# DLRM tower: one-hot ids spread by TensorE into PSUM instead of broadcast by DMA

## What was changed

The ids of the nine tables come in as one small transfer on ScalarE's queue and are cast to floats. For each table, one product on TensorE (a selecting matrix `pick` with the ids) spreads that table's ids over all partitions of a PSUM bank, in the two banks that layer 1 uses later. ScalarE reads this bank first (distances for its own chunks, one for even tables, two for odd ones), then VectorE does, with one `tensor_tensor` compare for two or three chunks in place of one `tensor_scalar` for each chunk. Products of zeros, whose results nobody reads, fill TensorE's first waits and also write `gram_ps`, whose clearing on VectorE is gone. The diff:

```diff
@@ -135,12 +134,15 @@
...
         row_id = sb("row_id", [P, RPP])
-        minus_row_id = sb("minus_row_id", [P, 1])
+        minus_row_id = sb("minus_row_id", [P, RPP])
         one = sb("one", [P, 1])
...
         warm = sb("warm", [P, 512], BF16)
-        distance = sb("distance", [P, B])
-        ids_bc = sb("ids_bc", [P, NS, B], I32)
+        distance = sb("distance", [P, 2, B])
+        ids_i = sb("ids_i", [NS, B], I32)
+        ids_row = sb("ids_row", [NS, B], F32R)
+        table_gap = sb("table_gap", [NS, NS], I32)
+        pick = sb("pick", [NS, NS, P], F32R)
         raw = sb("raw", [P, RAW, RPP * D])
@@ -162,7 +164,7 @@
...
         weights_in = sem("weights_in")
-        ids_in = [sem(f"ids_in{j}") for j in range(NS)]
+        ids_in = sem("ids_in")
         raw_in = [sem(f"raw_in{i}") for i in range(RAW)]
@@ -172,7 +174,9 @@
...
         distance_ready = sem("distance_ready")
-        gram_cleared = sem("gram_cleared")
+        pick_ready = sem("pick_ready")
+        ids_row_ready = sem("ids_row_ready")
+        ids_spread = sem("ids_spread")
         hi_ready = sem("hi_ready")
@@ -196,9 +200,6 @@
...
-            def load_ids(j):
-                sp.dma_start(ids_bc[:, j, :], ids_small[j:j + 1, :].broadcast_to([P, B])).then_inc(ids_in[j], 16)
-
             def load_table(j):
@@ -209,13 +210,10 @@
...
-            load_ids(0)
             load_table(0)
-            load_ids(1)
             load_table(1)
...
             for j in range(2, NS):
-                load_ids(j)
                 load_table(j)
@@ -240,6 +238,7 @@
...
                            ).then_inc(row_id_made, 1)
+            nc.gpsimd.iota(table_gap[:], pattern=[[1, NS]], base=0, channel_multiplier=-1).then_inc(row_id_made, 1)
             pool.wait_ge(index_in, 16)
@@ -250,6 +249,21 @@
...
+        def ids_bank(j):
+
+            return h1_ps[:, j % 2, :]
+
+        def compared(j):
+
+            return RPP - 1 - j % 2
+
+        def pieces(j):
+            return [(0, 2), (2, 4), (4, compared(j))]
+
+        def made_by_scalar(j):
+
+            return sum(RPP - compared(i) for i in range(j + 1))
+
         def slot_columns(t, slots):
@@ -308,41 +322,50 @@
...
-            def last_onehot(j):
+            def last_distances(j):
                 n = table_rows(j)
-                c = RPP - 1
-                act.wait_ge(ids_in[j], 16)
-
+                act.wait_ge(ids_spread, j + 1)
                 if j >= 1:
-                    act.wait_ge(last_onehot_ready, j)
-                nc.scalar.activation(distance[0:n, :], ids_bc[0:n, j, :], ACT.Abs, bias=minus_row_id[0:n, :]
-                                     ).then_inc(distance_ready, 1)
-                act.wait_ge(distance_ready, j + 1)
+                    act.wait_ge(last_onehot_ready, made_by_scalar(j - 1))
+                for c in range(compared(j), RPP):
+                    nc.scalar.activation(distance[0:n, RPP - 1 - c, :], ids_bank(j)[0:n, :], ACT.Abs,
+                                         bias=minus_row_id[0:n, c:c + 1]).then_inc(distance_ready, 1)
+
+            def last_onehots(j):
+                n = table_rows(j)
+                act.wait_ge(distance_ready, made_by_scalar(j))
...
                     act.wait_ge(bank_ready, fill_of["table", j - 2] + 1)
-                nc.scalar.activation(onehot[0:n, j % 2, c, :], distance[0:n, :], ACT.Relu, bias=one[0:n, :],
-                                     scale=-1.0).then_inc(last_onehot_ready, 1)
-
-
+                for c in range(compared(j), RPP):
+                    nc.scalar.activation(onehot[0:n, j % 2, c, :], distance[0:n, RPP - 1 - c, :], ACT.Relu,
+                                         bias=one[0:n, :], scale=-1.0).then_inc(last_onehot_ready, 1)
+
+
+            act.dma_start(ids_i[:], ids_small).then_inc(ids_in, 16)
             act.wait_ge(one_ready, 1)
...
             act.wait_ge(row_id_ready, 2)
-            for j in range(2):
-                high_part(j)
-                last_onehot(j)
+            last_distances(0)
+            last_onehots(0)
+            high_part(0)
+            last_distances(1)
+            high_part(1)
+            last_onehots(1)
             act.wait_ge(dense_in, 16)
...
             for j in range(NS):
+                if j + 2 < NS:
+                    last_distances(j + 2)
                 take_table(j)
...
                 if j + 2 < NS:
-                    last_onehot(j + 2)
+                    last_onehots(j + 2)
             act.wait_ge(weights_in, WEIGHTS)
@@ -376,22 +399,39 @@
...
             nc.vector.memset(one[:], 1.0).then_inc(one_ready, 1)
-
-            nc.vector.memset(gram_ps[:], 0.0).then_inc(gram_cleared, 1)
-            dve.wait_ge(row_id_made, 1)
+            dve.wait_ge(row_id_made, 2)
             nc.vector.tensor_copy(row_id[:], row_id_i[:]).then_inc(row_id_ready, 1)
-            nc.vector.tensor_scalar(minus_row_id[:], row_id_i[:, RPP - 1:RPP], -1.0, None, ALU.mult
+            nc.vector.tensor_scalar(minus_row_id[:], row_id_i[:], -1.0, None, ALU.mult
                                     ).then_inc(row_id_ready, 1)
+
+            gap = table_gap[:]
+            nc.vector.tensor_scalar(pick[:], bass.AP(gap.tensor, gap.offset, [*map(list, gap.ap), [0, P]]),
+                                    0.0, None, ALU.is_equal).then_inc(pick_ready, 1)
+            dve.wait_ge(ids_in, 16)
+            nc.vector.tensor_copy(ids_row[:], ids_i[:]).then_inc(ids_row_ready, 1)
             dve.wait_ge(row_id_ready, 2)
+
+            def compare(j, low, high):
+
+                n = table_rows(j)
+                ids = ids_bank(j)[0:n, :]
+                own = row_id[0:n, low:high]
+                (p_ids, b_step), (p_own, c_step) = ids.ap, own.ap
+                nc.vector.tensor_tensor(
+                    onehot[0:n, j % 2, low:high, :],
+                    bass.AP(ids.tensor, ids.offset, [list(p_ids), [0, high - low], list(b_step)]),
+                    bass.AP(own.tensor, own.offset, [list(p_own), list(c_step), [0, B]]),
+                    ALU.is_equal).then_inc(onehot_ready, 1)
+
             for j in range(NS):
                 n = table_rows(j)
-                dve.wait_ge(ids_in[j], 16)
+                dve.wait_ge(ids_spread, j + 1)
+                dve.wait_ge(distance_ready, made_by_scalar(j))
...
                     dve.wait_ge(bank_ready, fill_of["table", j - 2] + 1)
-                for c in range(RPP - 1):
-                    nc.vector.tensor_scalar(onehot[0:n, j % 2, c, :], ids_bc[0:n, j, :],
-                                            row_id[0:n, c:c + 1], None, ALU.is_equal).then_inc(onehot_ready, 1)
+                for low, high in pieces(j):
+                    compare(j, low, high)
                 dve.wait_ge(hi_ready, j + 1)
@@ -444,6 +484,21 @@
...
         def _(pe):
+            def keep_warm(n):
+
+                for k in range(n):
+                    last = nc.tensor.matmul(gram_ps[:, 16 * (k % 2):16 * (k % 2) + 16, :].rearrange("p g j -> p (g j)"),
+                                            warm[:, 0:P], warm[:], start=True, stop=True)
+
+            def spread_ids(j):
+                if j == 0:
+                    pe.wait_ge(pick_ready, 1)
+                    pe.wait_ge(ids_row_ready, 1)
+                if j >= 2:
+                    pe.wait_ge(onehot_ready, len(pieces(j - 2)) * (j - 1))
+                    pe.wait_ge(last_onehot_ready, made_by_scalar(j - 2))
+                nc.tensor.matmul(ids_bank(j), pick[:, j, :], ids_row[:], start=True, stop=True).then_inc(ids_spread, 1)
+
             def one_hot(j):
@@ -451,13 +506,20 @@
...
                 pe.wait_ge(hi_ready, j + 1)
+                ends = [high for _, high in pieces(j)]
                 for c in range(RPP):
-                    if c < RPP - 1:
-                        pe.wait_ge(onehot_ready, (RPP - 1) * j + c + 1)
+                    if c < compared(j):
+                        pe.wait_ge(onehot_ready, len(ends) * j + 1 + sum(c >= e for e in ends))
                     else:
-                        pe.wait_ge(last_onehot_ready, j + 1)
+                        pe.wait_ge(last_onehot_ready, made_by_scalar(j) - (RPP - 1 - c))
                     nc.tensor.matmul(bank_ps[:, r % RING, :], hi[0:n, j % 2, c * D:(c + 1) * D],
                                      onehot[0:n, j % 2, c, :], start=(c == 0), stop=False)
+                    if j == 0:
+                        keep_warm(1)
+                if j == 0:
+                    keep_warm(2)
+                if j + 2 < NS:
+                    spread_ids(j + 2)
                 pe.wait_ge(lo_ready, j + 1)
@@ -480,7 +542,6 @@
...
                 if t == 0:
-                    pe.wait_ge(gram_cleared, 1)
                     pe.wait_ge(dense_spread, 1)
@@ -552,9 +613,10 @@
...
             pe.wait_ge(warm_ready, 1)
-            for _ in range(WARM_UP):
-                nc.tensor.matmul(bank_ps[:, 0, :], warm[:, 0:P], warm[:], start=True, stop=True)
-
+            keep_warm(6)
+            spread_ids(0)
```

(3 more changed lines are left out.)

## The computation

```python
# 512 rows, 26 tables of 128 columns with 1000 to 125000 rows
e = jnp.stack([tbl_0[ids[:, 0]], ..., tbl_25[ids[:, 25]]], axis=1)
T = jnp.concatenate([r_dense[:, None, :], e], axis=1)        # (512, 27, 128)
Z = jnp.einsum('bnd,bmd->bnm', T, T)
z = Z[:, iu0, iu1]                                           # upper triangle, 351 pairs
h = jnp.concatenate([z, r_dense], axis=1)                    # (512, 479)
h = jnp.maximum(h @ W_top1 + b_top1, 0.0)                    # 512 wide
h = jnp.maximum(h @ W_top2 + b_top2, 0.0)                    # 256 wide
y = h @ W_top3
```

## Baseline

| what | value |
|---|---|
| time, median of 3 | 119.38 us (119.17 to 119.46) |
| profiled execution, its own time | 118.9 us |
| its span | 117.1 us |
| share of the chain of waits | GpSimd 62%, issue 19%, TensorE 10%, DMA 4% |
| busy | TensorE 90.3 us, VectorE 49.6 us, ScalarE 47.3 us, GpSimd 76.2 us |
| gathers, first to last start | 2.8 to 97.7 us |
| one-hot work on VectorE, from and to | 6.3 to 47.9 us |

### One profiled run, no edit

The page is one execution under the profiler, slowest core; times in us unless marked ns, Lnnn a source line. Parts: engine busy times, 40 slices in busy tenths (PEclk is TensorE's granted clock), DMA queues, the critical chain, the costliest instruction groups (busy, mean ns, idle before and its releaser), DMA issues.

```text
span 117.1 us, 3397 instructions
## 1 busy us (share of the span) xinstructions
PE 90.3 (77%) x1470; PEld 73.3 (63%) x1470; DVE 49.6 (42%) x117; ACT 47.3 (40%) x87; POOL 76.2 (65%) x75
## 2 busy tenths in 40 slices
PE   5928999993918999999703089499949997957993
PEld 2306888872807868887502067399639996855890
DVE  4089899999475399300060000423007303004230
ACT  5027868996656479512041031035203412402212
POOL 3777877878877778777767767767767765000000
PEclk9996799999999999999995558999999999999999
DMA  1899999999999981111211222212212222000000
GB/s 47 217 254 276 256 254 257 262 246 250 256 246 266 242 235 35 43 46 50 71 46 46 66 49 55 64 50 55 62 46 66 52 50 62 6 6 6 0 0 1
DMA packets 6631, 13.46 MB, mean 115 GB/s; under 512 B 2132, under 2 KB 2644, under 8 KB 6617
## 3 DMA queue, kind: packets, MB, share of 16 engines
q1 hardware_dynamic: 4440, 8.80, 30.7%
q0 software_dynamic: 2176, 4.46, 14.7%
HBM read 13.25 MB, written 0.00 MB: 113 GB/s over the span
## 4 chain that ended last, share of the span: by engine, by line
POOL 62%; issue 19%; PE 10%; DMA 4%; DVE 1%; POOLq 1%; ACT 1%
POOL rows L248 62%; PE bank_ps L540 3%; PE h_ps L527 2%; DMA rows<-tbl,index 2%; PE gram_ps L492 2%; DMA index<-ids_pt 2%; POOLq L120 1%; PE bank_ps L549 1%; PE bank_ps L505 1%; PE bank_ps L476 1%; DVE z L409 1%; ACT h L302 0%; DVE z L410 0%; DVE pairs L425 0%; ACT y L308 0%
## 5 line engine op out<-in xcount | busy, mean ns | idle before, releaser
L248 POOL DMA_INDIRECT rows<-tbl,index x68 | 75.4, 1109 | 21.7 <-issue 20.4
L393 DVE TENSOR_SCALAR onehot<-ids_bc,row_id 125x512 fp32r<-125x512 int32 x63 | 25.8, 478 | 9.8 <-DMA ids_bc<-ids_small 3.9
L277 ACT ACTIVATE T<-bank_ps 128x512 f32<-128x512 f32 (+1 forms) x20 | 11.2, 568 | 32.4 <-PE bank_ps L476 32.3
L476 PE MATMUL bank_ps<-ident,rows 128*128 128x128 f32 x68 | 11.9, 297 | 15.3 <-DMA rows<-tbl,index 13.6
L459 PE MATMUL bank_ps<-onehot,hi 125*128 125x512 f32 x72 | 19.8, 420 | 2.7 <-DVE onehot L393 2.7
L409 DVE STREAM_TRANSPOSE z<-gram_ps 128x416 f32<-128x416 f32 x4 | 2.5, 616 | 41.2 <-PE gram_ps L492 41.2
L476 PEld LDWEIGHTS bank_ps<-ident,rows 128*128 128x128 f32 x68 | 8.3, 150 | 18.2 <-DMA rows<-tbl,index 15.9
L463 PE MATMUL bank_ps<-onehot,lo 125*128 125x512 f32 x72 | 18.4, 399 | 0.0
L459 PEld LDWEIGHTS bank_ps<-onehot,hi 125*128 125x128 f32 x72 | 13.5, 197 | 6.2 <-ACT hi L264 3.6
L492 PE MATMUL gram_ps<-T 128*27 128x27 f32 x1024 | 13.0, 197 | 5.3 <-issue 4.6
L463 PEld LDWEIGHTS bank_ps<-onehot,lo 125*128 125x128 f32 x72 | 14.1, 196 | 3.1
(11 more groups left out here) (32 smaller groups left out, 45.8 us busy)
## 6 DMA issues: line engine op xcount, KB each, us to landing
raw<-tbl SPq DMA_DIRECT2D x9, 448.0 KB
ids_bc<-ids_small SPq DMA_DIRECT2D x9, 256.0 KB, 8.4
rows<-tbl,index POOLq DMA_INDIRECT x68, 3.5
w1z<-W SPq DMA_DIRECT2D x1, 702.0 KB
w<-W SPq DMA_DIRECT2D x1, 512.0 KB
raw<-tbl SPq DMA_DIRECT2D x9, 52.0 KB
dense_sb<-dense_t SPq DMA_DIRECT2D x1, 256.0 KB, 8.3
w1d<-W SPq DMA_DIRECT2D x1, 256.0 KB
```

What stands on the lines that cost most here:

```text
L248: nc.gpsimd.indirect_dma_start(out=rows[:, t, s - 1, :], out_offset=None, in_=tables[n], in_offset=bass.IndirectOffsetOnAxis(ap=index[:, t ...
L277: nc.scalar.activation(slot_columns(t, slots), bank_ps[:, r % RING, 0:len(slots) * P].rearrange("d (s b e) -> d s b e", b=P // 2, e=2), AC ...
L393: nc.vector.tensor_scalar(onehot[0:n, j % 2, c, :], ids_bc[0:n, j, :], row_id[0:n, c:c + 1], None, ALU.is_equal).then_inc(onehot_ready, 1)
L476: last = nc.tensor.transpose(bank_ps[:, r % RING, i * P:(i + 1) * P], rows[:, t, s - 1, :], ident[:])
```

## On the chip

New time over old: 0.947, so faster.

| | before | changed |
|---|---|---|
| median of the runs, us | 119.42 | 114.16 (112.20 to 115.38) |
| ratio to before | 1 | 0.947 (95% interval 0.931 to 0.964) |
| span of the profiled execution, us | 117.1 | 112.0 |
| gathers, busy us and mean ns | 75.4, 1109 | 67.5, 993 |
| last gather starts at, us | 97.7 | 90.05 |

The kernel is 5.3% faster, some 6 us.

A forecast was written before the change was run, and what follows sets the result against it. The prediction took GpSimd's chain of 68 gathers, stretched by VectorE's SBUF work, to bound the kernel. Its one counted term gave 119.4 - 4.5 = 114.9 us, expected between 112.6 and 118.4 us.

The forecast's parts named there:

- 4.5 us less stretching of the gathers: GpSimd's gathers beside VectorE's one-hot compares: the compares' share of the stretching, about 4.5 us, goes, and so from the end.
- Main cause: GpSimd's 68 gathers: some 11 us is stretching where VectorE works from SBUF to SBUF; compares reading PSUM leave gathers undisturbed.
- What the subtractions keep: VectorE's nine subtractions making the low parts: they stay and keep 6.5 us of gather stretching, an estimated 0.7 us each.
- The first Gram products, 4 to 8 us later: TensorE's first Gram products: start 4 to 8 us later from longer compares; TensorE's low busy time takes in most of it.
- All of the gathers' gain reaches the end: End of the kernel: the 4.5 us taken from the gathers comes off the time in full.
- Less DMA traffic: DMA transfers of the ids: the smaller transfers are off the chain, with no gain counted in the sum.
- The prediction's own rival: VectorE's compare, row ids still in SBUF, holds gathers like the subtraction, 4 us a table, not 2.9: 124 us; slower 0.13.

## Looking back

### Why the prediction was right, and which terms were off

The prediction was 114.9 us, by a sum of one term: 4.5 us less stretching of the gathers. The measured median is 114.16 us. The mechanism is shown. That the number came so close is partly luck: the gathers lost more than forecast, and less of what they lost reached the end.

- **Main cause, right.** GpSimd's 68 gathers were the chain that set the end, and VectorE's compares from SBUF stretched them. With the ids read from PSUM the gathers take 67.5 us busy instead of 75.4, and the kernel 0.947 of its time. With the same compares reading a copy of the ids in SBUF, the gathers took 83.2 us, TensorE waited 12.0 us for gathered rows again, and the kernel took 126.4 us; with the old single compares reading PSUM the gathers took 68.4 us. So it is the place that VectorE reads from. The Trainium skill, SBUF — State Buffer, section "SBUF: two separate sides", says that VectorE and GpSimd share one pair of SBUF ports as an exclusive lock, which VectorE takes for the whole instruction in a two-port mode, or with two SBUF inputs against a GpSimd operation that reads SBUF. The traces agree, with the gather held as such an operation would be: it takes 0.94 us beside a PSUM read, and one that starts inside an instruction with two SBUF inputs ends 0.81 us after that instruction does.
- **What the subtractions keep, mis-sized.** The prediction split the stretching of the gathers, some 11 us, into 4.5 us by the compares, which goes, and 6.5 us by the nine subtractions that make the low parts, 0.7 us for each, which stays. For the kernel before the split was right: in its trace 13 gathers start inside a compare and are 4.3 us longer in all than undisturbed ones of 0.94 us, and 9 start inside a subtraction and are 6.7 us longer. But the subtractions' part did not stay. In the changed kernel 27 gathers start inside a compare and are no longer than undisturbed ones; 7 start inside a subtraction and are 3.2 us longer. So 7.9 us went (75.4 - 67.5), and not 4.5. A subtraction holds only a gather that starts inside it, and until some 0.8 us after its own end (0.81 to 0.95 us in the two traces), so it takes more the earlier in it the gather starts: before on average 0.40 us into it, now 0.63 us, and two subtractions met no start at all. A likely reason, which no run tests: before, compares and subtractions mostly stood back to back, and a gather let go by one of them was followed by the next gather early in the next of them; now the gathers keep their own pace of one in 1.25 us. With seven of the nine subtractions reading PSUM (a run that leaves the true low parts out) the gathers fell to 65.2 us.
- **The first Gram products, 4 to 8 us later: wrong.** The prediction expected this from the longer compares. They start at 53.68 us, 0.27 us later than before, though the compares are longer (34.0 us busy for 27, 25.8 before for 63). Before, TensorE waited 1.87 and 2.86 us for gathered rows between the tables, and those waits went as well.
- **All of the gathers' gain reaches the end, as the sum has it: wrong.** The last gather starts 7.65 us earlier, the span shrinks by 5.1 us. TensorE's wait for rows fell from 13.6 to 0.4 us, and from 60 us on it is the bound: with the last gather 2.5 us earlier still (the subtractions reading PSUM) the kernel took 113.94 us, no less than the 112.20 and 113.85 us without that. The second Gram block starts 8.75 us earlier and gives back 2.4 us to gaps in which TensorE runs nothing, and 2.3 us to the clock, which fell to 1.2 GHz while it stood idle in the second gap: 24 layer-1 products took 4.72 us, against 2.84 us at 2.4 GHz. That leaves 4.1 us. Before, TensorE still waited 0.68 us for gathered rows at 99 us; that wait is gone too and the last gap is a little shorter, so that 5.1 us is left at the end.
- **Less DMA traffic is not the cause, as the prediction assumed.** The change takes 2.3 MB of broadcast ids off the DMA engines, which the prediction held to be off the chain. With the nine broadcast transfers put back unread, the gathers took 68.1 us and the kernel 113.69 us.
- **The prediction's own rival, that the two-tensor compare holds the gathers up because its row ids are still in SBUF** (124 us), did not come true: it takes both inputs in SBUF. With the ids there too the gathers were held, and the kernel took 126.4 us.

What stays open is the gaps in the Gram products. The runs show them, and that code arrives beside them (below); no run moved them. The share of the products of zeros that now fill TensorE's first waits is open too: no run leaves them out, though the first Gram products start no earlier with them.

### What to carry to other kernels

Where GpSimd issues gathers on the chain that sets the end, look at where VectorE's operands lie: an input moved to PSUM can be worth more than a faster VectorE instruction, even when it makes VectorE's own work longer. Compare the duration of the disturbed instruction with an undisturbed one of the same kind in the same trace, and count which of them start inside each disturber: that says what each disturber takes now, here 4.3 us by the compares and 6.7 us by the subtractions. It does not say what stays when one of them goes, because the other then meets the instructions at other moments: here 7.9 us went with the compares alone. Then ask which engine becomes the bound once the chain is shorter: here TensorE gave back about a third of what the gathers had gained.

### What the runs showed of the hardware

The long gaps in the Gram products come with loads of code. The changed kernel's DMA view in three stretches, 62.0 to 62.9, 66.0 to 66.87 and 98.0 to 98.9 us, each just ahead of a gap (packets, MB, share of the engines):

```profile
q8 instruction: 1, 0.02, 10.0%
...
q8 instruction: 1, 0.02, 7.4%
...
q8 instruction: 1, 0.02, 6.2%
```

In each stretch one packet of 16 KB is on the instruction queue, and the gaps run from 62.92 to 65.33, 66.87 to 69.06 and 98.90 to 100.80 us. Between the two gaps of the second block stand 128 products with their 128 weight loads, 256 instructions. The Trainium skill, Runtime: NRT & Kernel Launch, section "Instruction fetch mechanics", gives 16 KiB blocks of 256 instructions, whose fetch is mostly hidden; the spacing agrees, while the gaps, if they are such fetches, come to 8.6 us. That the loads cause the gaps is not shown: of the 12 packets on that queue only 5 stand just ahead of a gap. The gaps do belong to places in the program: in the changed kernel and all four runs made from it the third block's gap comes after its 169th product and the fourth's after its 170th, whatever the time. Before, TensorE's waits for gathers stood ahead of the second block, which then ran its 256 products without a gap.

A compare of one chunk takes 0.41 us on average with the ids in SBUF (2.86 us for seven, in the kernel before) and 0.68 us with the ids in PSUM (3.38 us for five, in the run with single compares). The ids are int32 in the first and fp32 in the second, so no run shows that the place alone makes the difference; for the two-tensor compare, with fp32 ids in both, it makes none (1318 ns from SBUF, 1313 ns from PSUM).
